# Two places in the order of a software pipeline: the third transposes of the hidden layer on TensorE, and a masked chunk on VectorE

### Which function is being tuned?

```python
# A: autocorrelation attention
corr = ifft(fft(q) * conj(fft(k))).real
w, idx = top_k(corr, 9); w = softmax(w)          # then a sum of 9 shifted values
x = x + tanh(g_xattn[0]) * out
# B: feed-forward layer, INTER = 1792, one of 32 hidden values kept
inter = xf @ c1_w.T @ c2_w.T
idx = argmax(inter in blocks of 32)
h = relu(xf @ w1.T) at idx, else 0
x = x + tanh(g_ffn[0]) * (h @ w2t)
# C: attention with latent keys, 16 heads; then D: a last feed-forward layer
attn = softmax((C_q @ W_qk) . C_kv / sqrt(32))
x = x + tanh(g_xattn[1]) * (attn @ V_up)
```

### What was edited?

On TensorE, the transposes of the third chunk go ahead of the weight coefficients and of the attention product; the hidden product of the fourth chunk stays behind the attention product. On VectorE, `top_eight` and `top_nine` become one function. In all steps but step 1 they stood together already. In step 1 the second masked chunk stood between them and now comes after both.

```diff
@@ TensorE, step
                 if c:
                     probs_T(2, sc)
                     probs_T(3, sc)
+                if b:
+                    hidden_T(2, sb_)
                 if a:
                     weight_coefficients(sa)
                 if c:
                     attended(sc)
                 if b:
-                    hidden_T(2, sb_)
                     hidden(3, sb_)
@@ VectorE
-            def top_eight(s):
+            def top_nine(s):
                 dve.wait_ge(*a_corr.upto(s))
...
                 dve.tensor_scalar(nmx[:], mx[:, :, 0], -1.0, None, ALU.mult).then_inc(a_nmx.sem, 1)
-
-            def top_nine(s):
-
                 for n in range(CT):
                     m = dve.match_replace(cut[:, n, :], mx[:, n, :], corr[:, n, :], NEG)
@@ VectorE, step
                 if a and t != 1:
-                    top_eight(sa)
                     top_nine(sa)
                 if b:
                     hidden_low(0, sb_)
                 if t == 1:
-                    top_eight(sa)
+                    top_nine(sa)
                 if b:
                     masked_hidden(1, sb_)
-                if t == 1:
-                    top_nine(sa)
```

### What does the profiler show before the change?

The page is one execution under the profiler, slowest core; times in us unless marked ns, Lnnn a source line. Parts: engine busy times, 40 slices in busy tenths (PEclk is TensorE's granted clock), DMA queues, the critical chain, the costliest instruction groups (busy, mean ns, idle before and its releaser), DMA issues.

```text
span 413.3 us, 7447 instructions
## 1 busy us (share of the span) xinstructions
PE 382.1 (92%) x2690; PEld 276.5 (67%) x2690; DVE 324.9 (79%) x733; ACT 212.1 (51%) x593; POOL 79.5 (19%) x104
## 2 busy tenths in 40 slices
PE   6887989999999999999999999999999899998961
PEld 3335855787768777886788668866887678764540
DVE  2957995899789987998799979996999697546631
ACT  5756511647174726481657256633755245469551
POOL 1287735100110011001100020003000230032153
PEclk9999999999999999999999999999999999999996
DMA  8965400020012001010102010201000472022142
GB/s 264 338 189 194 147 2 25 1 79 2 14 38 77 2 0 52 25 54 2 52 2 76 2 51 3 78 0 51 2 28 2 152 268 89 2 73 70 65 131 75
DMA packets 19172, 28.67 MB, mean 69 GB/s; under 512 B 1728, under 2 KB 10944, under 8 KB 19136
## 3 DMA queue, kind: packets, MB, share of 16 engines
q1 hardware_dynamic: 9552, 17.50, 12.9%
q0 software_dynamic: 1616, 6.42, 4.5%
q10 hardware_dynamic: 7968, 4.26, 3.3%
HBM read 22.02 MB, written 6.29 MB: 69 GB/s over the span
## 4 chain that ended last, share of the span: by engine, by line
PE 78%; DVE 9%; ACT 6%; issue 4%; POOL 1%; ACTq 0%; DVEq 0%; POOLq 0%
PE bank L889 17%; PE bank L869 17%; PE bank L773 11%; PE bank L836 6%; PE bank L831 3%; PE bank L809 3%; PE bank L972 3%; PE bank L795 2%; PE bank L935 2%; PE bank L859 2%; PE bank L949 2%; PE bank L905 2%; PE bank L850 2%; PE bank L915 2%; ACT probs_all L633 1%
## 5 line engine op out<-in xcount | busy, mean ns | idle before, releaser
L452 POOL TENSOR_TENSOR vare<-mv,eps 128x1 f32<-128x1 f32 x32 | 7.4, 231 | 281.9 <-DVE mv L1174 281.9
L633 ACT ACTIVATE probs_all<-bank,nsmax 128x128 f32<-128x128 f32 x128 | 45.3, 390 | 24.0 <-DVE nsmax L1293 24.0
L596 ACT ACTIVATE hT_hi<-bank 128x512 fp32r<-128x512 f32 (+1 forms) x32 | 17.5, 546 | 76.7 <-PE bank L773 76.7
L889 PE MATMUL bank<-w_hi,hT_hi 128*128 128x512 f32 x112 | 35.4, 432 | 0.8 <-ACT hT_hi L596 0.6
L869 PE MATMUL bank<-w_hi,x1T_hi 128*128 128x512 f32 (+1 forms) x128 | 34.0, 387 | 0.3 <-DVE x1T_lo L1334 0.3
L869 PE MATMUL bank<-w_lo,x1T_hi 128*128 128x512 f32 (+1 forms) x128 | 31.4, 367 | 0.0
L889 PE MATMUL bank<-w_hi,hT_lo 128*128 128x512 f32 x112 | 31.3, 395 | 0.0
L869 PE MATMUL bank<-w_hi,x1T_lo 128*128 128x512 f32 (+1 forms) x128 | 31.3, 366 | 0.0
L889 PE MATMUL bank<-w_lo,hT_hi 128*128 128x512 f32 x112 | 31.3, 395 | 0.0
L836 PE MATMUL bank<-work,inv 128*128 128x512 f32 x64 | 29.0, 596 | 0.9 <-DVE work L1226 0.9
L633 ACT ACTIVATION_READ_ACCUMULATOR probs_all<-bank,nsmax 128x1 f32 x128 | 29.4, 229 | 0.0
(11 more groups left out here) (174 smaller groups left out, 865.8 us busy)
## 6 DMA issues: line engine op xcount, KB each, us to landing
probs_all<-in_w SPq DMA_DIRECT2D x8, 512.0 KB, 4.0
scratch<-probs_all ACTq DMA_DIRECT2D x14, 256.0 KB, 2.3
ctx_in<-in_ctx SPq DMA_DIRECT2D x8, 256.0 KB, 3.2
x_and_x<-in_x SPq DMA_DIRECT2D x8, 256.0 KB, 3.6
q_and_va<-in_ctx_t SPq DMA_DIRECT2D x8, 256.0 KB, 2.7
x_and_x2n<-in_w SPq DMA_DIRECT2D x3, 512.0 KB, 5.7
q_and_va<-in_w SPq DMA_DIRECT2D x3, 512.0 KB, 3.9
probs_all<-in_c2r SPq DMA_DIRECT2D x2, 448.0 KB, 8.1
```

The lines of the kernel that those rows point to most:

```text
L596: act.activation(hT_hi[:, 0:n], bank[4][:, 0:n], ACT.Copy).then_inc(b_hT.sem, 1)
L633: e = act.activation(pr[:, k % 2, r, :], bank[k][:, r * P:(r + 1) * P], ACT.Exp, bias=nsmax[:, r, k:k + 1], accum_out=sums[:, r, k:k + 1])
L889: m = pe.matmul(bank[7][:], x[:, k * P:(k + 1) * P], w[:, k0 // P + k, :], start=q == 0 and j == 0, stop=q == nq - 1 and j == len(passes) - 1)
```

### How long did it take before?

| | |
|---|---|
| median of 3 runs | 415.1 us (415.09 to 415.27) |
| profiled execution | 415.09 us, span 413.3 us |
| TensorE (PE) busy | 382.1 us, 92% |
| VectorE (DVE) busy | 324.9 us, 79% |
| ScalarE (ACT) busy | 212.1 us, 51% |
| mean granted clock of TensorE | 0.99 |
| share of the chain that ended last | PE 78%, DVE 9%, ACT 6%, issue 4% |
| in step 2 (begins near 73 us): `masked_hidden(2)` on DVE | 99.08 to 99.77 us |
| in step 2: first matmul of `weight_coefficients` | 99.22 us |
| in step 6: the same two | 227.49 to 228.18 us; 227.64 us |

### What was predicted before the run?

The prediction took TensorE to bound the kernel: 415.1 us before, plus 3.6 for six waits, plus 1.2 in step 1, less 0.4 in the last step, gives 419.5 us, with a range of 417.4 to 421.0.

### What happened to the run time?

The edit cost 1.0% of the run time.

The changed kernel takes 419.0 us (median of 4 runs, 418.71 to 419.32), the kernel before 415.1 us (4 runs). The ratio is 1.0102, with a 95% interval of 1.0091 to 1.0114: slower by 3.9 us. Over all 27 executions of the changed kernel on record the times run from 418.71 to 420.62 us, with a median of 419.44 us. The profiled execution took 418.94 us, with a span of 417.1 us.

The account below looks back on a forecast made before the run.

Parts of the forecast that it names:

- Six waits of 0.6 us: TensorE, six steps with all three stages: waits 0.54 us plus a handover for the third masked chunk; 3.6 us in all.
- VectorE doesn't suffer from the later coefficients: Repeated step: VectorE's next use of the coefficients starts only after the last mask, so their delay doesn't hold it.
- The delay is not made up later in the step: Repeated step: the 0.6 us goes on to its end, since the next step's beginning hangs on TensorE's last product.
- In step 8: Last step, without a new block: transposes fill part of TensorE's 0.69 us wait before the attention product; 0.4 us back.
- Step 1 costs 1.2 us: Step 1: late second chunk moves VectorE's low part from 50.06 to 51.25 us; mask, mix products and mixing product follow.
- forecast 1.6: Step 1, TensorE: second masked chunk, wanted at 48.29 us, ends near 49.9, so TensorE stands 1.6 us.
- The sum, 419.5 us: Whole kernel: 415.1 + 3.6 + 1.2 - 0.4 = 419.5 us; slower by over 0.2% had chance 0.91.
- The way to not slower: Steps make up 0.6 us each, step 1 hides its wait: 414.8 us; chances: faster by over 0.2% 0.04, within 0.05.

### Why was the prediction right, and which step of it was not?

The main cause of the 3.9 us is that TensorE, which works through its list in order, now reaches the transposes of the third hidden chunk before VectorE has masked it, in each of the six steps that have all stages (steps 2 to 7). In a middle step the masked chunk ends at 230.58 us and the transposes start at 230.63 us, after a wait; the step grew from 42.81 to 43.42 us. With TensorE's new order in steps 2 to 8 and nothing else changed the kernel took 418.46 us, where the kernel before took 415.43 us. With the transposes placed just behind the weight coefficients, where the chunk is ready, it took 415.20 us, where the kernel before took 415.47 us.

**Point by point:**

- Six waits of 0.6 us, 3.6 us in all, taken as the end of the masked chunk less the time at which TensorE came to the place, plus a handover. Right: the six steps lost 3.53 us. The Trainium skill (TensorE: Matmul & The Clock Gate, Step-by-step: what each phase is for) says that matmuls stay in program order and only weight loads are pulled ahead; the trace agrees, as no later matmul came in front of the wait, though the coefficients that follow had their input.
- VectorE doesn't suffer from the later coefficients, as its products with them come only behind its last mask. Right: in the middle step of the changed kernel they start at 232.52 us without idle time before them.
- The delay is not made up later in the step. Right: 3.53 us / 6 = 0.59 us stays of each.
- In step 8, which has no new block, the early transposes fill part of a wait of 0.69 us and give 0.4 us back. Right: the idle time fell to 0.25 us, and with TensorE's order changed in step 8 alone the kernel took 414.87 us against 415.47 us.
- Step 1 costs 1.2 us, all of it handed down by VectorE: the second masked chunk waits behind the ninth-value work, its copy comes late, and the mixing product follows by 1.2 us. **Here the step failed, and that its size came out is luck.** The mixing product was 1.17 us late, but VectorE's part is 0.68 us: with VectorE's order alone changed the mixing product was 0.68 us late. The low part did start 1.16 us late, as foreseen (TensorE stood 1.46 us for the second chunk, forecast 1.6). But the instruction behind it, which had taken 1.17 us while a subtraction on GpSimd ran beside it (from 43.89 to 51.29 us), now ran after that subtraction had ended (at 50.72 us) and took 0.68 us. The other 0.5 us are TensorE's: in step 1, too, it stands for the third chunk, 1.49 us. With TensorE's order changed, VectorE's order of before, and matmuls in most of that wait to keep the clock up, the mixing product was 0.50 us late. The prediction left out what the transposes' new place does in step 1.
- The sum, 419.5 us, was 0.5 us over the measured 419.0 us. In the profiled executions the terms add up to 4.29 us at the fourth chunk of step 8 (1.17 + 3.53 - 0.41), and the start of the changed kernel was 0.50 us earlier, which gives the 3.79 us between the two there. The six other kernels that were traced started 0.17 to 0.94 us later than the kernel before. Whether the changed kernel starts early in all its runs isn't known, as only one of them has a trace; its 27 executions on record have a median of 419.44 us.
- The way to not slower: each step makes up its wait, and step 1 hides its own, which was put at 414.8 us (415.1 less the 0.4 us of step 8 is 414.7). Neither happened, by the 0.59 us that each step kept and the 1.17 us of step 1.

The two halves of the change don't add up by themselves. With TensorE's order alone the kernel took 420.47 us (median of 4 runs), more than with the whole change. In its trace TensorE stood 1.74 us for the third chunk in step 1, and its granted clock went from 1.00 to 0.50 for some 3 us. This slow clock cost 1.5 us: the mixing product was 1.99 us late, and 0.50 us late with matmuls in the wait, which kept the clock at 1.00. The clock doesn't fall each time: the fastest run of TensorE's order alone, 418.51 us, had a mean granted clock of 0.993, against 0.984 to 0.988 in the other three. In the trace of the whole change TensorE has already stood 1.46 us for the second chunk, reaches the third one later, stands 1.49 us, and keeps its clock. So VectorE's half costs 0.7 us by itself in the trace, and it may save the slow clock; that it does so in every run isn't shown.

### What carries over to other kernels?

Before a piece of work is moved up in an engine's list, compare the time at which its input is ready with the time at which the engine comes to the new place, in every kind of step. Here TensorE lost 0.6 us in each of six steps, stood 1.5 us in one, and gained 0.4 us in one. One place further back, behind work that was ready (1.9 us of coefficients), the transposes cost 0.04 us a step. A change elsewhere in the step moves what runs beside an instruction, and so its duration, as with the 1.17 and 0.68 us of step 1. And measure the halves of a change apart, as each can hide what the other costs.

### What did the runs show of the hardware that was not expected?

- TensorE's granted clock fell to 0.50 while the engine stood 1.74 us, with one idle of 0.48 us shortly before, and was back at 1.00 some 3 us later. Waits of 1.46 and 1.49 us in the same step of the changed kernel left it at 1.00. But the length of the wait alone doesn't decide it. In the trace of the kernel with matmuls in the wait the clock fell near 11 us, behind waits of 1.25 and 1.43 us. The changed kernel has waits of 1.23 and 1.43 us at the same two places, within 0.01 us of the same times, and kept 1.00. The fall at 11 us cost 1.42 us, as the transforms took 3.44 instead of 2.02 us. The Trainium skill (TensorE: Matmul & The Clock Gate, What's actually happening) describes a gate that passes half of the pulses or all of them, 1.2 or 2.4 GHz; the windows agree, with 0.50 over two whole microseconds and 1.00 on both sides.
- The same VectorE instruction (128x512, two inputs and an output in SBUF) took 1.17 us when it started beside a GpSimd subtraction and 0.68 us when it did not: a later start ran faster and gave 0.5 us back. Two more VectorE instructions of step 1 in the kernel before end as such a subtraction ends: one of 1.15 us (128x4) at 46.33 us, where the subtraction ends at 46.30, and one of 1.09 us (128x256, bf16) at 59.36 us, where it ends at 59.22. This looks like a wait for GpSimd inside the instruction's time; no run here takes GpSimd's work away.
- The start of the kernel, up to the first products of step 1, shifted by up to 1.44 us between profiled executions (26.89 to 28.33 us). Between these two, 1.42 us is the slow clock of the first point. The other traces lie from 27.39 to 28.03 us, and why isn't shown: the first load of x doesn't set it, as two traces in which VectorE's first statistics start at 5.28 us have 26.89 and 27.56 us. Terms of half a microsecond are better read from differences between two places of one trace.
